# Two joins of the last image go from VectorE to GpSimd, the first value chunk is weighed on VectorE, and all orders are rewritten

### What does this kernel compute?

```python
def reference(x, w3, w5, w7, Wk, Wv, Wr, Wo, ln_g, ln_b, w_decay, u):   # x: [32, 96, 56, 56]
    x = x + depthwise_3_5_7(_gn(x))          # 32 channels with each kernel size
    x = x + _L1_conv_ref(_gn(x), ...)
    return x

def _L1_conv_ref(x, ...):
    xs = transpose(x.reshape(B, C, H * W), (0, 2, 1))
    k, v, r = xs @ Wk.T, xs @ Wv.T, xs @ Wr.T
    x_fwd = wkv_scan(real_w, u, k, v)         # y = (A*p + Bw*v) / (A*q + Bw), p and q decayed sums
    x_bwd = flip(wkv_scan(real_w, u, flip(k), flip(v)))
    h = sigmoid(r) * 0.5 * (x_fwd + x_bwd)
    h = layer_norm(h) * ln_g + ln_b           # over the 96 channels
    return h @ Wo.T                           # back to [B, C, H, W]
```

### What does the change do?

The joins of the first two chunks of the last image (units 7 and 8) go to GpSimd: the addition in its `quotient`, the multiplication as `gate.3.7` and `gate.3.8`. The first value chunk of image 0 is weighed on VectorE out of PSUM with the bias, in place of a ScalarE pass and a GpSimd multiplication; chunks 1 to 6 stay on GpSimd. The biases of the projections get a matmul group, a semaphore and a step apart from the bounds of the overflow check, and `scale2` computes the scale of the weights before that of the bounds. A scan can be split in its key and value half. The order lists of all five engines are new; on VectorE the check of the bounds (`judge`, `flag`, `asked`) comes before the last scan and not among the last chunks.

```diff
+POOL_JOINS = 2
+FIRST_BY_POOL = 1
...
+        def weighed_by_pool(b, o):
+            return b.r in WEIGHED_BY_POOL and o >= FIRST_BY_POOL
+        def joined_by_pool(n, g):
+            return n.r < IMAGES - 1 or g < NU + POOL_JOINS
...
             def scale2(b):
-                act.wait_ge(s_squares, b.count(1, 1))
                 act.wait_ge(s_var2, b.count(1, 1))
-                act.activation(log_var2[:, 0:1], small2[:, 1:2], ACT.Ln, bias=gn_eps[0:C, 0:1])
+                act.activation(log_var2[:, 0:1], small2[:, 1:2], ACT.Ln, bias=gn_eps[0:C, 0:1]).then_inc(s_log2, 1)
+                act.wait_ge(s_log2, b.count(2, 1))
+                act.activation(rsq2[:, 0:1], log_var2[:, 0:1], ACT.Exp, scale=-0.5).then_inc(s_rsq2, 1)
+                act.wait_ge(s_squares, b.count(1, 1))
                 act.activation(log_var2[:, 1:], squares2[:, :], ACT.Ln, bias=tiny[:, 0:1]).then_inc(s_log2, 1)
-                act.wait_ge(s_log2, b.count(1, 1))
-                act.activation(rsq2[:, :], log_var2[:, :], ACT.Exp, scale=-0.5).then_inc(s_rsq2, 1)
+                act.wait_ge(s_log2, b.count(2, 2))
+                act.activation(rsq2[:, 1:], log_var2[:, 1:], ACT.Exp, scale=-0.5).then_inc(s_rsq2, 1)
...
             def quotient(n, g):        # GpSimd
                     pool.tensor_tensor(v, v, r, ALU.mult).then_inc(s_quot, 1)
-                    if n.r < IMAGES - 1:
+                    if joined_by_pool(n, g):
                         pool.wait_ge(s_quot, n.count(DIRS, g + 1))
                         pool.tensor_tensor(mine, mine, v, ALU.add).then_inc(s_ysum, 1)
...
-            def bias_and_bounds(b):    # PE
+            def biases(b):
                 pe.wait_ge(s_wg, b.count(1, 1))
+                for i in range(3):
+                    last = pe.matmul(small2[:, 4 + i:5 + i], wg[:, b.half, i * C:(i + 1) * C], negm2[:, 0:1],
+                                     start=True, stop=True)
+                last.then_inc(s_kvr, 1)
+
+            def bounds(b):
                 pe.wait_ge(s_norms, b.count(1, 1))
-                for i in range(3):
-                    pe.matmul(small2[:, 4 + i:5 + i], wg[:, b.half, i * C:(i + 1) * C], negm2[:, 0:1],
-                              start=True, stop=True)
...
-            def bias_and_bounds(b):    # VectorE
+            def take_biases(b):
+                dve.wait_ge(s_kvr, b.count(1, 1))
+                dve.tensor_copy(kvr_bias[:, b.half, :], small2[:, 4:7]).then_inc(s_bias, 1)
+
+            def bounds(b):
                 dve.wait_ge(s_small, b.count(1, 1))
-                dve.tensor_copy(kvr_bias[:, b.half, :], small2[:, 4:7]).then_inc(s_bias, 1)
...
 PE_ORDER
-    ... convolve.0.0-2 mean1.1 convolve.0.3 negated.1 convolve.0.4 transposes.0 convolve.0.5-7 square1.1
-    convolve.0.8-9 scales.1 convolve.0.10-15 parts.0.0-1 convolve.1.0 mean2.0 output.0 filler.0.28 square2.0
-    convolve.1.1 values.0.0 bias.0 keys.0.0 convolve.1.2 values.0.1 keys.0.1 ...
+    ... convolve.0.0-6 mean1.1 convolve.0.7 negated.1 convolve.0.8 square1.1 convolve.0.9
+    scales.1 convolve.0.10-15 transposes.0 parts.0.0-1 filler.0.37 convolve.1.0 mean2.0 convolve.1.1 output.0
+    square2.0 convolve.1.2-3 bias.0 keys.0.0 values.0.0 convolve.1.4 filler.0.38 keys.0.1 values.0.1 ...
 DVE_ORDER
-    means2.0 norms2.0 output.0 weights2.0 bias.0 scan.0.0 stats1.2.0 scan.0.1 stats1.2.1 sums.0.0 scan.0.2 add.1.0
+    aggregate.0 means2.0 output.0 norms2.0 weights2.0 bias.0 add.1.0 stats1.2.0-1 weigh.0.0 scank.0.0 scanv.0.0
+    scan.0.1 stats1.2.2 scan.0.2 stats2.1.0 sums.0.0 add.1.1 scan.0.3 ...
...
-    weigh.3.3 scan.3.2-3 scaled.2.3 weigh.3.4 sums.3.0-2 scan.3.4 weigh.3.5 scaled.2.4 scan.3.5 sums.3.3-4
-    scaled.2.5 weigh.3.6 scan.3.6 sums.3.5 scan.3.7 scaled.2.6 scan.3.8 sums.3.6 scan.3.9 sums.3.7-8 scan.3.10-11
-    sums.3.9 join.3.7 scan.3.12 join.3.8-9 sums.3.10-11 scan.3.13 scaled.3.0 join.3.10 sums.3.12 scaled.3.1-2
-    join.3.11 sums.3.13 quotient.3.12 scaled.3.3 join.3.12 quotient.3.13 join.3.13 scaled.3.4 judge.3
-    finish.3.4 flag.3 asked.3 scaled.3.5-6 finish.3.5-6
+    weigh.3.3 scaled.2.3 scan.3.3 sums.3.1-2 weigh.3.4 scan.3.4 weigh.3.5 scaled.2.4 scan.3.5 weigh.3.6 sums.3.3
+    scan.3.6 scaled.2.5 sums.3.4-5 scan.3.7 scaled.2.6 scan.3.8 sums.3.6 scan.3.9 sums.3.7 scan.3.10 sums.3.8-9
+    judge.3 scan.3.11-12 flag.3 asked.3 scan.3.13 scaled.3.0 sums.3.10 join.3.9 sums.3.11 scaled.3.1 join.3.10
+    sums.3.12 scaled.3.2 sums.3.13 quotient.3.12 join.3.11-12 quotient.3.13 scaled.3.3 join.3.13 scaled.3.4
+    finish.3.4 scaled.3.5-6 finish.3.5-6
 POOL_ORDER
-    gate.2.11 quotient.2.13 quotient.3.0 gate.2.12 quotient.3.1 gate.2.13 quotient.3.2-11 asked.3
+    gate.2.10 quotient.2.12 gate.2.11-12 quotient.2.13 quotient.3.0-2 gate.2.13 quotient.3.3-7 gate.3.7
+    quotient.3.8-9 gate.3.8 asked.3 quotient.3.10-11
```

More of the change, by code:

```diff
@@ L235 @@
[L235 to L239, removed]
@@ L279 @@
[L279 to L283, removed]
@@ L289 @@
[L289 to L293, removed]
@@ new lines @@
+    square2.0 convolve.1.2-3 bias.0 keys.0.0 values.0.0 convolve.1.4 filler.0.38 keys.0.1 values.0.1 convolve.1.5
+    keys.0.2 filler.0.39 values.0.2 keys.0.3 convolve.1.6 values.0.3 convolve.1.7 values.0.4 keys.0.4 convolve.1.8
+    values.0.5 bounds.0 keys.0.5 convolve.1.9 values.0.6 keys.0.6 convolve.1.10 receptance.0.0 convolve.1.11
+    receptance.0.1-2 mean1.2 receptance.0.3-6 negated.2 convolve.1.12-13 filler.0.29 square1.2 convolve.1.14
+    filler.1.0 convolve.1.15 filler.1.1 scales.2 parts.1.0-1 filler.1.2-4 convolve.2.0 mean2.1 filler.1.5-6
@@ new lines @@
+    convolve.2.1 filler.1.7-8 square2.1 filler.1.9 convolve.2.2 filler.1.10-12 values.1.0 filler.1.13-14 bounds.1
+    filler.1.15-16 centre.0.0 bias.1 convolve.2.3 keys.1.0 convolve.2.4-6 residual.0.0 keys.1.1 convolve.2.7
+    variance.0.0 keys.1.2 mean1.3 values.1.1 keys.1.3 centre.0.1 negated.3 values.1.2 variance.0.1 square1.3
+    project.0.0 keys.1.4 residual.0.1 scales.3 centre.0.2 project.0.1 values.1.3 variance.0.2 values.1.4 convolve.2.8
+    keys.1.5 centre.0.3 values.1.5 keys.1.6 convolve.2.9 variance.0.3 convolve.2.10-11 values.1.6 residual.0.2
@@ new lines @@
+    receptance.1.0 centre.0.4 project.0.2 variance.0.4 residual.0.3 convolve.2.12 project.0.3 centre.0.5
+    convolve.2.13 variance.0.5 residual.0.4 project.0.4 convolve.2.14 residual.0.5 centre.0.6 receptance.1.1
+    convolve.2.15 variance.0.6 convolve.3.0-2 project.0.5 convolve.3.3 parts.2.0-1 receptance.1.2-3 centre.1.0
+    receptance.1.4 mean2.2 receptance.1.5-6 convolve.3.4 variance.1.0 square2.2 convolve.3.5 residual.0.6 bounds.2
+    project.0.6 centre.1.1 bias.2 values.2.0 keys.2.0-1 residual.1.0 variance.1.1 keys.2.2 values.2.1 project.1.0
@@ new lines @@
+    residual.1.6 square2.3 variance.2.0 project.1.6 keys.3.0 centre.2.1 bounds.3 bias.3 variance.2.1 values.3.0
+    residual.2.0 keys.3.1 values.3.1 centre.2.2 keys.3.2 variance.2.2 values.3.2 project.2.0 centre.2.3 residual.2.1
+    project.2.1 keys.3.3 variance.2.3 values.3.3 residual.2.2 keys.3.4 project.2.2 values.3.4 centre.2.4 variance.2.4
+    residual.2.3 keys.3.5 values.3.5 keys.3.6 project.2.3 centre.2.5 values.3.6 receptance.3.0 variance.2.5
+    residual.2.4 receptance.3.1 project.2.4 centre.2.6 warm.3.0-1 variance.2.6 residual.2.5 project.2.5 warm.3.2-8
@@ L315 @@
-    place.1.1 scan.0.8 aggregate.1 scan.0.9 means2.1 norms2.1 sums.0.7-8 weights2.1 scan.0.10-12 stats1.3.0 bias.1
-    sums.0.9 stats1.3.1-2 sums.0.10-11 scaled.0.0 weigh.1.0 add.2.0 scan.0.13 weigh.1.1 scan.1.0 weigh.1.2
-    scan.1.1 negate1.3 scaled.0.1 scan.1.2 stats2.2.0 means1.3 sums.0.12-13 sums.1.0-1 weigh.1.3 scaled.0.2
-    scan.1.3 weigh.1.4 scan.1.4 weigh.1.5 add.2.1 sums.1.2 scan.1.5 sums.1.3-4 scaled.0.3 add.2.2 stats2.2.1
-    weigh.1.6 scan.1.6-7 scaled.0.4 scan.1.8 add.2.3 sums.1.5 add.2.4 sums.1.6-7 scaled.0.5 scan.1.9 stats2.2.2-3
@@ L320 @@
-    place.2.0 sums.1.8 stats2.2.4 add.2.5 stats2.2.5 scaled.0.6 place.2.1 scan.1.10-11 aggregate.2 scan.1.12
-    sums.1.9 means2.2 norms2.2 sums.1.10 weights2.2 sums.1.11 scan.1.13 bias.2 add.3.0 scaled.1.0 weigh.2.0
-    scan.2.0 weigh.2.1 scan.2.1 sums.1.12-13 scaled.1.1 sums.2.0 weigh.2.2 scan.2.2 stats2.3.0 sums.2.1 weigh.2.3
-    scan.2.3 scaled.1.2 weigh.2.4 scan.2.4 sums.2.2 add.3.1 sums.2.3 weigh.2.5 stats2.3.1 scaled.1.3 scan.2.5
-    add.3.2 weigh.2.6 scan.2.6 scaled.1.4 scan.2.7 sums.2.4 scan.2.8 sums.2.5-6 scaled.1.5 sums.2.7 stats2.3.2
@@ L325 @@
-    scan.2.9 add.3.3 stats2.3.3 add.3.4 place.3.0 scaled.1.6 scan.2.10 stats2.3.4 add.3.5 stats2.3.5 place.3.1
-    scan.2.11 aggregate.3 sums.2.8 means2.3 norms2.3 sums.2.9 weights2.3 sums.2.10 scan.2.12 scaled.2.0 bias.3
-    scan.2.13 sums.2.11 weigh.3.0 scan.3.0 scaled.2.1 weigh.3.1 scan.3.1 weigh.3.2 sums.2.12 scaled.2.2 sums.2.13
-    weigh.3.3 scan.3.2-3 scaled.2.3 weigh.3.4 sums.3.0-2 scan.3.4 weigh.3.5 scaled.2.4 scan.3.5 sums.3.3-4
```

(74 more changed lines are left out.)

124 lines of the change are left out of this document (59 added, 65 removed).

### What did one profiled run look like?

One profiled execution on the slowest core, in us unless ns is written; L12 is line 12 of the kernel. 1 busy time (PEld: TensorE's weight loads), 2 busy tenths in 40 slices (PEclk: granted clock), 3 DMA queues, 4 the chain that ended last, 5 costly groups with the idle time before them and its releaser, 6 DMA issues. The chain is left out here.

```text
span 318.7 us, 5339 instructions; the slowest of 8 cores (315.0 to 318.7 us)
## 1 busy us (share of the span) xinstructions
PE 290.8 (91%) x1696; PEld 179.3 (56%) x1696; DVE 283.5 (89%) x441; ACT 220.6 (69%) x409; POOL 166.2 (52%) x191
## 2 busy tenths in 40 slices
PE   5999998999986899989999999999898988987993
PEld 5889985676973555547756544466332334472331
DVE  3878264999999999999999999999999999999863
ACT  4399546664965856876899597468777688855762
POOL 0052734561569694866885595737196673051100
PEclk9999999999999999999999999999999999999588
DMA  6952454004641030231130100122100010000012
GB/s 172 316 163 80 114 147 152 3 25 120 167 125 58 0 99 1 74 96 51 45 110 2 34 27 19 47 64 70 48 22 22 28 40 22 22 22 0 25 52 86
DMA packets 14914, 22.05 MB, mean 69 GB/s; under 512 B 2336, under 2 KB 11552, under 8 KB 14880
## 3 DMA queue, kind: packets, MB, share of 16 engines
q1 hardware_dynamic: 14064, 21.03, 22.5%
q10 hardware_dynamic: 816, 0.60, 0.7%
HBM read 12.00 MB, written 4.82 MB: 53 GB/s over the span
## 5 line engine op out<-in xcount | busy, mean ns | idle before, releaser
L1362 DVE TENSOR_TENSOR_SCAN states<-decay_ps,states,terms 96x448 f32<-96x448 f32 x96 | 103.9, 1126 | 0.8
L1024 PE MATMUL conv_ps<-planes,wmat_hi 128*128 128x196 f16 x576 | 78.7, 250 | 0.6 <-POOL planes L863 0.6
L1024 PE MATMUL conv_ps<-planes,wmat_lo 128*128 128x196 f16 x288 | 71.9, 250 | 0.0
L1372 DVE SCALAR_TENSOR_TENSOR states<-terms,eu,states 96x896 f32<-96x896 f32 x56 | 63.6, 1158 | 0.1
L1024 PEld LDWEIGHTS conv_ps<-planes,wmat_hi 128*128 128x128 f16 x576 | 52.9, 98 | 18.1 <-issue 16.8
L882 POOL TENSOR_TENSOR yfirst<-states 96x448 f32<-96x448 f32 x28 | 32.8, 1181 | 41.1 <-ACT states L772 23.5
L884 POOL TENSOR_TENSOR states<-states 96x448 f32<-96x448 f32 x26 | 33.2, 1278 | 34.6 <-ACT states L772 34.6
L1030 PE MATMUL v_ps<-ring,wg 96*96 96x448 f32 x80 | 41.4, 599 | 2.2 <-DVE terms L1342 1.2
L1030 PE MATMUL k_ps<-ring,wg 96*96 96x448 f32 x88 | 41.2, 550 | 0.6 <-ACT th L764 0.3
L770 ACT ACTIVATE states<-states 96x448 f32<-96x448 f32 x56 | 31.7, 566 | 10.0 <-DVE states L1372 10.0
L863 POOL TENSOR_TENSOR planes<-xwin,planes 128x496 f16<-128x496 f32 (+2 forms) x24 | 28.1, 1175 | 12.0 <-ACT planes L737 11.9
(11 more groups left out here) (141 smaller groups left out, 444.0 us busy)
## 6 DMA issues: line engine op xcount, KB each, us to landing
xpix<-in_pix_dram SPq DMA_DIRECT2D x12, 392.0 KB, 5.7
out_dram<-res SPq DMA_DIRECT2D x28, 168.0 KB, 1.9
ring<-xpix SPq DMA_DIRECT2D x42, 98.0 KB
xwin<-in_win_dram SPq DMA_DIRECT2D x4, 496.0 KB, 4.9
xwin<-in_win_dram SPq DMA_DIRECT2D x4, 480.0 KB, 4.8
xwin<-in_win_dram SPq DMA_DIRECT2D x4, 464.0 KB, 4.6
ring<-xpix ACTq DMA_DIRECT2D x6, 98.0 KB
terms<-in_taps_dram SPq DMA_DIRECT2D x1, 320.0 KB, 8.5
```

Source lines behind the costliest of these rows:

```text
L1024: last = pe.matmul(conv_ps[t % 2][:, side * PLANE:(side + 1) * PLANE], tap, view[:, bh:bh + BI, bw:bw + BJ], start=(at == 0), stop=(at == ...
L1362: dve.tensor_tensor_scan(state[:, buf(n, g), skip:size], aw.broadcast_to([C, size - skip]), pixels(term, n, g, 1, skip), first, ALU.mult, ...
L1372: dve.scalar_tensor_tensor(both, pixels(terms, n, g, pair=True), eu[:, 0:1], both, ALU.mult, ALU.add).then_inc(s_sums, 1)
```

### How long did it take before?

| | |
|---|---|
| time, median of 3 (lowest, highest) | 320.78 us (320.31, 325.26) |
| profiled execution, its own time | 320.5 us |
| its span, slowest core (all cores) | 318.7 us (315.0 to 318.7) |
| PE busy | 290.8 us (91%) |
| VectorE busy | 283.5 us (89%) |
| ScalarE busy | 220.6 us (69%) |
| GpSimd busy | 166.2 us (52%) |
| mean granted PE clock of the slowest core | 0.979 |

### What did the forecast say?

The prediction took VectorE to bound the kernel from about 54 us until the last forward scans, with PE nearly as full. It summed 320.8 - 3.0 (start) - 1.5 (tail), new orders 0, to 316.3 us, range 312.8 to 320.6.

### What happened to the run time?

New time over old: 1.059, so slower.

| | before | after |
|---|---|---|
| time, median (lowest, highest) | 320.56 us (320.31, 325.26) | 342.15 us (337.54, 345.74) |
| profiled execution, its own time | 320.5 us | 341.49 us |
| its span, slowest core (all cores) | 318.7 us (315.0 to 318.7) | 339.7 us (330.7 to 339.7) |
| VectorE busy | 283.5 us (89%) | 291.2 us (86%) |
| PE busy | 290.8 us (91%) | 311.0 us (92%) |

The kernel became slower: ratio 1.059, interval 1.045 to 1.074. The ratios compare only executions within 1.5% of the fastest in which neither die ran at a lower clock and over 1% longer than the other (after, 341.49 and 337.54 us), while medians take all executions; by the medians the loss is 21.6 us.

The account below looks back on a forecast made before the run.

Parts of the forecast that it names:

- VectorE bounds the kernel from 54 us on: From about 54 us until the last forward scans VectorE is the limit, so only its saved work or idle time counts.
- The start gains 3.0 us: Before the first scan: it starts 1.4 us sooner, with about 1.6 us of other work already done; 3.0 us.
- The tail gains 1.5 us: Last units: two joins leave VectorE, 2.4 us less, counted as 1.5 us because the last matmuls may limit.
- The new orders move work between full engines, counted 0: Rest of the new order lists: work only moves between engines that are already full; counted as 0 us.
- The strongest way to the other side, 323 us: Last image: GpSimd's slower joins delay PE, the lower clock covers the tail, new orders open a middle wait; 323 us.
- the chance of 4% for slower: Whole kernel: probability 0.04 that the change makes it slower by over 2%.

### Why was the prediction wrong?

**Main cause.** The kernel takes 342.2 us and not 320.6 because of its new order lists: all parts of the change on the old lists took 321.6 us. The main path of the loss, shown for about half of it, is the clock of the matmul engine (PE). With the new list its granted clock falls to the lower level, 1.2 in place of 2.4 GHz, after five pauses on the slowest core, for 51 us in all, where the slowest core before had 13 us. PE had little to spare (87.7 of 90 us busy in the middle before), so at the lower clock the value chunks come late and VectorE, which bounds the kernel, stands 3.21 and 3.67 us before single chunks. Over the span VectorE stands 48.5 us in place of 35.2. That the falls cause this standing was shown by filling PE's pauses with matmuls whose result nobody reads. Fillers in the pauses of 85 to 126 us, extra work, kept the clock whole there, and from 85 us to the backward direction of image 1 VectorE stood 0.6 us in place of 7.4 (profiled core 1 against the slowest core of the kernel after); the kernel took 336.6 us. Fillers in the later pauses too gave 332.4 us, and VectorE stood 37.2 us: 9.8 of the 21.6 us came back (ratio to before 1.033, interval 1.027 to 1.039, in place of 1.059), and 11.8 did not. The Trainium skill, page "TensorE: Matmul & The Clock Gate", section "HAM oscillation — how this bites in real kernels", tells of a matmul kernel whose pauses put PE back to half rate again and again; the trace agrees, with a granted clock of 0.50 or 1.00 and nothing between.

The new list does not make PE pause more. From 60 to 318 us it has 12 pauses over 0.6 us, with neither a matmul nor a weight load, before (core 4), 12.4 us in all, and 14 after (core 3), 12.7 us. They stand at other places. Why the clock falls after one pause and not after another is not shown: on core 4 before it stayed whole after one of 2.01 us. What a fall costs also hangs on the order behind it. In the kernel before, five parts of a convolution put together and nothing else cost 1.2%: the wait for a value chunk became 2.6 to 3.8 us on the cores whose clock had fallen at 97 to 99 us for 6.8 us or more, and 0.7 us on the others, where it had been 0 to 0.8.

**Second cause.** VectorE is busy 7.7 us longer though it does less. The joins less the weighing took 1.8 us away, but 14 small operations are held until an operation of GpSimd ends, for 10.6 us in all (3 and 1.0 us before): -1.8 + 9.6 = 7.8, near the 7.7 measured. The norms of 96x16 elements take 2.81 us in place of 0.22 beside four GpSimd operations in a row. Moved to where GpSimd stands they took 0.20 us, and the interval around them shrank by 2.4 us. The Trainium skill, page "VectorE: DVE Perf Modes", section "Two Vector instructions with no wait between them", says that VectorE reads a second SBUF input through an interface that it shares with GpSimd; the held operations here that were looked at one by one have two SBUF inputs, while scans beside the same GpSimd work kept their 1.12 us, so the trace agrees. That this port is what holds them was not isolated.

The two add up on the slowest cores: 13.3 us more standing and 7.7 us more work are the 21.0 us between the spans. They also meet: one of PE's pauses ahead of the fall at 102 us is a wait of 0.90 us for the held norms. With all pauses filled VectorE stands 2.0 us more than before and works 9.8 us more, so what the fillers did not bring back is busy time of VectorE. That the held operations cost run time is argued from this and not shown. Moving those of image 1 gained nothing clear in any of three kernels: 341.5 us against 342.2 without fillers, 339.3 against 336.6 with the early ones, 331.5 against 332.4 with all. Two cores at nearly equal clock, 322.8 us with all pauses filled and these operations moved and 315.2 us before, differ by 7.6 us, of which 6.6 are busy time of VectorE. The held operations that are left were not moved.

**Step by step.**

- *VectorE bounds the kernel from 54 us on.* Right for the kernel before, and its consequence was drawn from half of it: the same windows showed PE busy 87.66 of 90 us. With so little to spare PE became the bound where its clock fell, whatever the list was meant to do.
- *The start gains 3.0 us.* The mechanism came: the wait for the bias fell from 2.19 to 0.98 us and the 2.42 us for GpSimd went. But the first scan starts at 54.98 us and not at 53.3, 1.7 us later in place of 1.4 sooner. The new list puts an addition and two statistics ahead of it, which I had counted as 1.6 us that fit in the gap; they take 0.61, 1.03 and 1.05 us, each statistic being two operations, with a wait of 0.56 us for pixels between them. By the start of the first backward direction the kernel after is 0.5 us behind (84.7 against 84.2). The gain was mis-sized from 3.0 to about nothing. With the parts on the old lists the first scan did start 1.3 us sooner, close to the 1.4 forecast, and that was gone by the first backward direction too (84.6 against 84.1 us).
- *The tail gains 1.5 us.* Nothing came. With only the parts on the old lists VectorE stood 3.58 us for GpSimd in the tail, more than the 2.4 us of the joins it had lost. With the new lists the clock was at 0.51 in 310 to 324 us and VectorE had 11.38 of 14 us of work. The low clock at the end, from which I had cut the gain, covers a longer stretch.
- *The new orders move work between full engines, counted 0.* This is the step that failed. They are the whole loss: 321.6 us without them, 342.2 with them, by PE's clock and by VectorE's longer operations. The lists were read for where work goes, not for where PE would have nothing to do.
- *The strongest way to the other side, 323 us.* It named much of the mechanism: pauses of PE, a lower clock and a wait in the middle, though the pauses came at other places and were not longer in all. It hung it on the two joins in the tail and priced it at 2 us. The joins made no difference; the falls of the clock lie from 85 us on and the price was about ten times larger. With the chance of 4% for slower, the range had no room for it.

### What carries over to other kernels?

When an order list is written anew and PE is as busy as here (91%), walk through PE's list for places where it waits, at all stages, and price a pause by what the following engines lose at the lower clock, not by its own length. Here that was about 0.4 us for each us at it, an estimate from two cores of one execution, and nothing for a fall of up to 6.8 us at 98 us in the kernel before. Look also at which small operations of VectorE come to lie beside long runs of GpSimd: their length in the old trace holds only for the old neighbours. And run the parts of a change on the old order first: here that separates 0 us from 21 us at once.

### What did the runs show of the hardware that was not expected?

- The clock fell after pauses of 1.0 to 1.6 us amid dense work, and then stayed low for 3.4 to 17.1 us (3.4 to 13.7 in the kernel after). In the kernel after, core 3, the falls at 126, 245 and 310 us go with these lines of PE (in brackets the pause before):

```profile
125.70 0.50 PE L930 MATMUL small_ps<-square_sum,cst 128*8 128x4 f32 x14 [1.31 <-DVE square_sum L1269]
...
243.14 0.33 PE L961 MATMUL small_ps<-mv,cst 96*96 96x1 f32 x2 [1.55 <-DVE mv L1310]
...
310.44 1.80 PE L1084 MATMUL conv_ps<-th,cst 96*96 96x448 f32 x2 [1.08 <-POOL th L906]
```

In the kernel before, core 4, no fall followed this longer pause:

```profile
101.34 1.03 PE L1066 MATMUL ln_ps<-th,cst 96*96 96x448 f32 x2 [2.01 <-POOL th L893]
```

- The same instructions on eight cores fell at different places: in one execution of one kernel the mean clocks ran from 0.926 to 0.978, and the spans from 323.3 to 337.1 us. Such a kernel is timed by its unluckiest core: taking one bunch of convolutions apart removed a fall and gained 1.7 us at most by the medians (340.5 against 342.2), and filling the pauses early and late gained 9.8.
- An operation of VectorE on 96x16 elements lasted 2.81 us and is recorded as busy for all of it. GpSimd's operations stretch in the same places (1.91 and 2.02 us in place of 1.13), each beside a sum of VectorE over 96x896 elements that had started 0.2 and 0.1 us sooner and kept its 1.12 and 1.14 us. Busy time can grow with no work added.
